# A routed expert layer, attention, and the expert layer again: the order of loads and constants in the kernel's first microseconds

### Which function is being tuned?

```python
x = x + 0.5 * moe(layernorm(x))
x = x + attention(layernorm(x))
x = x + 0.5 * moe(layernorm(x))
# moe: logits = flat @ router_w.T; two of 16 experts by logits + bias, softmax over the two;
#      each expert: (silu(x @ gate_e) * (x @ up_e)) @ down_e, hidden width 128;
#      plus a shared expert with hidden width 256: (silu(x @ sh_gate.T) * (x @ sh_up.T)) @ sh_down.T
# attention: per batch, causal self-attention (16 heads of 16) over the first 256 rows, and
#      cross-attention of the other rows to 64 rows compressed out of the first 256
```

### What was edited?

Four things are reordered, and no arithmetic is changed:

- SP issues the first two pairs of rows ahead of everything, then the router's weights, the shared gate/up weights, the bias and `shared_down`, then the other six pairs of rows. The eight DMAs of the attention weights are issued at the end of phase 0, ahead of `wq` and `expert_down`.
- POOL makes only the identity (2 of the 39 steps), then splits the router's weights and the two shared weights, then makes the other constants, then goes on with splits 2 to 18.
- PE waits at its start for 2 steps, not 39, and for all 39 ahead of phase 1. DVE makes `head_parity` ahead of phase 1. `cmask` therefore moves out of `logits`, which phase 0 uses, into `combined_rows_fifth`.
- ACT executes one silu of a single column, out of the identity, as its first instruction.

```diff
-        cmask = flat(logits[:])[:, 0:P]
+        cmask = xa_fifth[:, 0, 0:P]
@@ SP
+            for i in range(2):
+                sp.dma_start(ring[:, i], x_v[i]).then_inc(token_in[i].sem, 16)
+            sp.dma_start(rw, rw_t.rearrange("(k p) e -> p k e", p=P)).then_inc(weights_in.sem, 16)
             for m, w in enumerate((shg_t, shu_t)):
                 sp.dma_start(raw[:, m, :, :], w.rearrange("(k p) h -> p k h", p=P)).then_inc(raw_in[m].sem, 16)
-            sp.dma_start(rw, rw_t.rearrange("(k p) e -> p k e", p=P)).then_inc(weights_in.sem, 16)
...
+            def load_attention_weights():
...
-                    load_tokens(ph, range({"": 0, "T": PB}.get(before, NS), PB))
+                    load_tokens(ph, range({"": 2, "T": PB}.get(before, NS), PB))
...
                 if ph["n"] == 0:
+                    load_attention_weights()
                     k = NE + 2
@@ POOL, behind the identity
+            gp.wait_ge(weights_in.sem, 16 * 3)
+            gp.tensor_copy(rw_h, rw).then_inc(router_split.sem, 1)
+            gp.wait_ge(router_split.sem, 1)
+            gp.tensor_tensor(rw_l, rw, rw_h.bitcast(F32), ALU.subtract).then_inc(router_split.sem, 1)
...
+            split(0)
+            split(1)
             gp.memset(ones_b[:], 1.0).then_inc(consts.sem, 1)
...
-            for k in range(NE + 3):
...
+            for k in range(2, NE + 3):
+                split(k)
@@ ACT
+            act.wait_ge(gp_step.sem, 2)
+            act.activation(th[:, 0, 0:1], ident[:, 0:1], ACT.Silu)
@@ DVE
-            dve.wait_ge(gp_step.sem, GP_STEPS)
...
             for ph in phases:
+                if ph["n"] == 1:
+                    dve.wait_ge(gp_step.sem, GP_STEPS)
+                    dve.tensor_reduce(parity[:, 0:1], cmask, AX.X, ALU.add).then_inc(parity_step.sem, 1)
...
@@ PE
-            pe.wait_ge(gp_step.sem, GP_STEPS)
-            pe.wait_ge(consts.sem, 1)
+            pe.wait_ge(gp_step.sem, 2)
...
             for ph in phases:
+                if ph["n"] == 1:
+                    pe.wait_ge(gp_step.sem, GP_STEPS)
+                    pe.wait_ge(consts.sem, 1)
```

More of the change, by code:

```diff
@@ L477, in _ @@
         def _(sp):
+            for i in range(2):
+                sp.dma_start(ring[:, i], x_v[i]).then_inc(token_in[i].sem, 16)
+            sp.dma_start(rw, rw_t.rearrange("(k p) e -> p k e", p=P)).then_inc(weights_in.sem, 16)
             for m, w in enumerate((shg_t, shu_t)):
                 sp.dma_start(raw[:, m, :, :], w.rearrange("(k p) h -> p k h", p=P)).then_inc(raw_in[m].sem, 16)
-            sp.dma_start(rw, rw_t.rearrange("(k p) e -> p k e", p=P)).then_inc(weights_in.sem, 16)
             sp.dma_start(rb[:], rbias.rearrange("(a e) -> a e", a=1).broadcast_to([P, NE])).then_inc(weights_in.sem, 16)
             sp.dma_start(sd[:], shd_t.rearrange("(k p) d -> p k d", p=P)).then_inc(weights_in.sem, 16)
[L485 to L491, removed]
+            def load_attention_weights():
+                for dst, src in ((wk_s, wk), (wv_s, wv), (wo_s, wo), (w1_s, w1)):
+                    sp.dma_start(dst[:], src.rearrange("(k p) n -> p k n", p=P)).then_inc(attn_in.sem, 16)
+                sp.dma_start(w2_s[:], w2).then_inc(attn_in.sem, 16)
+                sp.dma_start(b1_s[:], b1.rearrange("(p a) -> p a", a=1)).then_inc(attn_in.sem, 16)
+                for k in range(KC):
+                    sp.dma_start(b2_s[:, k:k + 1], b2[k * P:(k + 1) * P].rearrange("(p a) -> p a", a=1))\
+                        .then_inc(attn_in.sem, 16)
             def load_rows(ph, i, s):
@@ L648, in _, with split @@
                                   pattern=[[-1, P]], channel_multiplier=1))
+            gp.wait_ge(weights_in.sem, 16 * 3)
+            gp.tensor_copy(rw_h, rw).then_inc(router_split.sem, 1)
+            gp.wait_ge(router_split.sem, 1)
+            gp.tensor_tensor(rw_l, rw, rw_h.bitcast(F32), ALU.subtract).then_inc(router_split.sem, 1)
+            loads = [1, 1] + [2] * NE + [1]
+            def split(k):
+                e = k - 2
+                gp.wait_ge(raw_in[k % 4].sem, 16 * sum(loads[k % 4:k + 1:4]))
+                hi, lo = (sg_h[:, k], sg_l[:, k]) if k < 2 else (eg_h[:, e], eg_l[:, e]) if e < NE else (wq_h[:], wq_l[:])
+                gp.tensor_copy(hi, raw[:, k % 4]).then_inc(raw_split.sem, 1)
+                gp.wait_ge(raw_split.sem, raw_split.done(k, 1))
+                gp.tensor_tensor(lo, raw[:, k % 4], hi.bitcast(F32), ALU.subtract).then_inc(raw_split.sem, 1)
+            split(0)
+            split(1)
             gp.memset(ones_b[:], 1.0).then_inc(consts.sem, 1)
@@ L1584, in attention @@
                         last_sum(ph, n, n % 2)
-            dve.wait_ge(gp_step.sem, GP_STEPS)
-            dve.tensor_reduce(parity[:, 0:1], cmask, AX.X, ALU.add).then_inc(parity_step.sem, 1)
-            dve.wait_ge(parity_step.sem, 1)
-            dve.tensor_scalar(parity[:, 1:2], parity[:, 0:1], -1.0, 1.0, ALU.mult, ALU.add).then_inc(parity_step.sem, 1)
             for ph in phases:
+                if ph["n"] == 1:
+                    dve.wait_ge(gp_step.sem, GP_STEPS)
+                    dve.tensor_reduce(parity[:, 0:1], cmask, AX.X, ALU.add).then_inc(parity_step.sem, 1)
+                    dve.wait_ge(parity_step.sem, 1)
+                    dve.tensor_scalar(parity[:, 1:2], parity[:, 0:1], -1.0, 1.0, ALU.mult, ALU.add)\
+                        .then_inc(parity_step.sem, 1)
                 if not ph["chained"]:
```

11 lines of the change are left out of this document (removed).

### Where does the old version spend its time?

The page is one execution under the profiler, slowest core; times in us unless marked ns, Lnnn a source line. Parts: engine busy times, 40 slices in busy tenths (PEclk is TensorE's granted clock), DMA queues, the critical chain, the costliest instruction groups (busy, mean ns, idle before and its releaser), DMA issues. The chain is left out here.

```text
span 1859.2 us, 35672 instructions
## 1 busy us (share of the span) xinstructions
PE 1470.4 (79%) x11274; PEld 1241.7 (67%) x11275; DVE 1063.1 (57%) x3355; ACT 614.9 (33%) x1254; POOL 842.1 (45%) x1060
## 2 busy tenths in 40 slices
PE   3988976999987889788787889699783649699760
PEld 3888876988875558655685668588552439598650
DVE  4688745644436676757765775243654666473332
ACT  2333312444433333243223332244331213244220
POOL 4545795555553200221183007655424535656636
PEclk9999987999997999899887989799777769799785
DMA  3643323556553113312231022356423551365555
GB/s 110 197 142 110 99 72 103 167 162 154 162 158 111 46 61 97 111 38 69 69 118 59 24 75 72 112 166 159 137 71 95 159 164 58 108 156 168 159 163 181
DMA packets 175219, 215.72 MB, mean 116 GB/s; under 512 B 18800, under 2 KB 156144, under 8 KB 175088
## 3 DMA queue, kind: packets, MB, share of 16 engines
q0 software_dynamic: 28416, 77.63, 16.3%
q1 hardware_dynamic: 100976, 92.32, 15.6%
q10 hardware_dynamic: 45696, 44.05, 7.3%
HBM read 119.56 MB, written 94.37 MB: 115 GB/s over the span
## 5 line engine op out<-in xcount | busy, mean ns | idle before, releaser
L778 POOL DMA_INDIRECT rows_and_results<-normalised_by_token,rows_of_slots x336 | 319.6, 951 | 227.8 <-PE bank L1608 143.2
L718 POOL DMA_INDIRECT gathered_results<-slot_results,slot x128 | 122.2, 955 | 301.4 <-DVE combined_rows L1447 229.6
L1388 DVE TENSOR_TENSOR rows_transposed_low<-bank,rows_transposed_high 128x512 fp32r<-128x512 f32 x168 | 116.0, 691 | 245.2 <-ACT rows_transposed_high L897 174.7
L1619 PE MATMUL bank<-expert_gate_up_high,rows_transposed_high 128*128 x672 | 212.9, 317 | 29.8 <-DVE rows_transposed_low L1388 14.8
L1620 PE MATMUL bank<-expert_gate_up_low,rows_transposed_high 128*128 x672 | 196.0, 292 | 3.6 <-issue 3.3
L1621 PE MATMUL bank<-expert_gate_up_high,rows_transposed_low 128*128 x672 | 194.7, 290 | 0.0
L1775 PE MATMUL bank<-expert_down,hidden_work 128*128 x672 | 187.8, 404 | 2.8 <-DVE hidden_work L1404 2.3
L793 POOL TENSOR_SCALAR keys_high<-iota,place_in_page_of_choice 128x128 fp32r<-128x128 f32 x96 | 57.7, 601 | 288.2 <-issue 225.2
L1619 PEld LDWEIGHTS bank<-expert_gate_up_high,rows_transposed_high 128*128 128x128 f32 x672 | 133.9, 199 | 46.3 <-issue 44.7
L1619 PE MATMUL bank<-rows_transposed_high,shared_gate_up_high 128*128 128x256 f32 x512 | 160.9, 314 | 1.1 <-DVE hidden_work L1121 1.1
L1620 PE MATMUL bank<-rows_transposed_low,shared_gate_up_high 128*128 128x256 f32 x512 | 154.5, 302 | 0.0
(11 more groups left out here) (275 smaller groups left out, 3700.3 us busy)
## 6 DMA issues: line engine op xcount, KB each, us to landing
slot_results<-rows_and_results ACTq DMA_DIRECT2D x168, 256.0 KB
partial_sums<-rows_and_results SPq DMA_DIRECT2D x96, 256.0 KB, 2.1
rows_and_results<-partial_sums SPq DMA_DIRECT2D x72, 256.0 KB, 2.7
normalised_by_token<-normalised_rows SPq DMA_DIRECT2D x64, 256.0 KB, 3.2
rows_and_results<-in_L_attn_hidden_states SPq DMA_DIRECT2D x32, 256.0 KB, 3.1
normalised_rows<-partial_sums SPq DMA_DIRECT2D x24, 256.0 KB
out<-normalised_rows SPq DMA_DIRECT2D x24, 256.0 KB
rows_and_results<-normalised_by_token,rows_of_slots POOLq DMA_INDIRECT x336
```

Of the source, the lines that this page charges most:

```text
L718: gp.indirect_dma_start(into[:, t, k, :], None, ys[part], bass.IndirectOffsetOnAxis(ap=slot[:, b, k, 2 * i + t:2 * i + t + 1], axis=0))\
L778: gp.indirect_dma_start(rows[:, i % NS, t, :], None, norm_d, bass.IndirectOffsetOnAxis(ap=listed[:, page:page + 1], axis=0))\
L1388: dve.tensor_tensor(flat(xt_l[:, k]), bank[k][:], flat(xt_h[:, k]).bitcast(F32), ALU.subtract)\
L1619: pe.matmul(out_, lh, rh, start=first, stop=False)
```

### How long did it take before?

| | |
|---|---|
| median of 3 runs | 1761.8 us (1752.4 to 1766.2) |
| span of the profiled execution | 1859.2 us |
| PE busy | 1470.4 us, 79% |
| DVE busy | 1063.1 us, 57% |
| POOL busy | 842.1 us, 45% |
| ACT busy | 614.9 us, 33% |
| mean granted clock of PE | 0.876 |

### Did it help?

Faster: a run takes 0.8% less time than it did.

The changed kernel takes 1747.05 us (median of 9 runs, 1739.8 to 1750.9), the kernel before 1765.4 (9 runs, 1752.4 to 1768.6). The ratio is 0.992, with a 95% interval of 0.9899 to 0.9941: 14 us, between 10 and 18. Forecast were 15.2 us and 1746.6.

The account below looks back on a forecast made before the run. PE's start was taken as bound by a serial chain from POOL's constants through DVE and ACT. Terms: 17.2 - 1.3 + 0.2 - 0.5 - 0.4 = 15.2 us off 1761.8, giving 1746.6; range 1737 to 1758.

Parts of the forecast that it names:

- What bound the start: Start of phase 0: PE waits for ACT, ACT for DVE, DVE for POOL's constants; PE idle until 27.5 us.
- The chain of the rows: Start of phase 0: row loads, statistics, layer norm and ACT's rows would allow PE's first router matmul at 12.0 us.
- The chain of the weights: Start of phase 0: `shared_down`'s landing and POOL's splits, the later chain, put the router matmul at 12.8, gaining 17.2 us.
- The stall of the second group: Phase 0, second layer norm: slowed to 5.1 us by POOL's work beside it, it stalls PE by 1.3 us.
- The table load: Phase 0, ACT: silu's second table load falls away, a gain of 0.2 us, between 0 and 1.3.
- `head_parity`, 0.5: Ahead of phase 1: DVE makes it where it has no idle time, costing 0.5 us, between 0 and 0.6.
- The attention weights at phase 1: Start of phase 1: their loads delay the store of normalised rows 4 to 5 us, mostly covered; cost 0.4 us.
- Rival C: Phase 1 pays: late store, ACT late for pair 4, PE's clock drops; gain 9 us, time 1753; chance 0.10.
- The attention weights at the start: First microseconds: removing their loads is worth nothing beyond what is counted, since nobody waited for the rows.
- The clock: Phase 0, PE: its clock rises as before, effect 0, with 4 us lost as the bad end.
- Rival D: Phase 0: PE's pause keeps its clock low for up to six pairs; 20 us slower, time 1782; chance 0.02.

Follow-up runs that it names:

- e5: The changed kernel, unchanged, measured and profiled again; ratio 0.9931 to the kernel before.
- e10: The changed kernel, unchanged, measured a third time, on the same chip as e9; 1745.2 us, ratio 0.9898 to the kernel before.
- e2: The kernel before with only SP's new order of loads, the other engines as before; ratio 1.0004 to the kernel before.
- e3: The kernel before with only the POOL, PE, DVE and ACT parts of the change, SP's loads in the old order; ratio 0.9959 to the kernel before.
- e4: The changed kernel with POOL's old order, all 39 constants and then the splits; ratio 0.9961 to the kernel before.
- e1: The kernel before, unchanged, measured again with a profile of its own; ratio 1.0011, profiled span 1764.5 us.
- e8: The changed kernel, but POOL's first split waits for the router's weights alone, and bias and `shared_down` load behind pair 4; ratio 0.9901 to the kernel before.
- e7: The changed kernel without ACT's early silu of one column; ratio 0.9919 to the kernel before.
- e6: The changed kernel with the attention weights loaded again ahead of pairs 2 to 7 of the rows; ratio 0.9918 to the kernel before.
- e9: The kernel of e8, with POOL's first split also waiting for DVE's first layer norm; 1746.2 us, ratio 0.9903 to the kernel before.

### Why was the prediction right, step by step?

The time was forecast at 1746.6 and measured at 1747.05. That the two meet within half a microsecond is luck: the forecast started from a median of 3 runs of the kernel before, 1761.8, and its 9 runs have 1765.4. At the first sums 17.3 us were gained in the profiled execution (16.6 and 16.8 in e5 and e10). The sum's terms up to there, 17.2 - 1.3 + 0.2, said 16.1; the other two, 0.5 and 0.4, lie in phase 1. Term by term:

- **What bound the start: right.** e2 against e3 and e4 shows it: with POOL, PE and DVE as before, moving the loads does nothing.
- **The chain of the rows, 12.0 forecast: 12.6, and 13.4 in e5.** The layer norm ended at 7.9 (8.1 forecast), but from ACT's first rows to the end of the low part it was 4.6 us, where the kernel before has 3.8. The step had left out that DVE takes the statistics of pairs 2 to 4 first and now waits for their rows. It didn't decide the time because the weights were as late; that is luck.
- **The chain of the weights, 12.8 forecast: 13.5,** 13.9 in e10. The term was undersized by the landing of `shared_down`, 9.06 against 8.4; the 4.4 us of splits were 4.34. So 16.4 us were gained at the router matmul in place of 17.2.
- **The stall of the second group, 1.3 us: 0, and the path to PE was misread.** The layer norm took 3.2 and not 5.1. The prediction let PE wait for the transposes of pair 2 and gave it 0.8 us to spare. The wait that ends last is the one for `logits` of pair 1, 2.7 us behind the layer norm in every profile but e4, where PE was busy longer, and there was nothing to spare: in e1 PE stood 0.77 us for it. In the profile after no stall came, because the layer norm was short and DVE began it 0.9 us sooner behind the first router matmul; in e5 PE stood the same 0.77 us as in e1. That the splits and constants can stretch it is real: the cast at 15.15 stretched a step to 0.28, in e3 a memset of 0.95 stretched one to 0.77, and in e8 the splits stretched the whole by 1.7. But beside the short constants in the profile after, two of the 17 steps grew, by 0.16 us together.
- **The table load, 0.2 forecast: 0.2 to 0.3** (e7).
- **`head_parity`, 0.5:** the instruction at 75.61 puts the next one to 76.00, 0.4 us. What it costs at the end wasn't measured.
- **The attention weights at phase 1, 0.4:** there was no wait. The profile after, around the start of phase 1 (answering to the earlier trace rows):

```profile
75.61 0.29 DVE L1601 TENSOR_REDUCE head_parity<-combined_rows_fifth 128x1 f32<-128x128 f32 x1
...
80.69 2.43 SPq L550 DMA_DIRECT2D normalised_by_token<-normalised_rows  x1
...
DMA to landing us min/median/max: 3.4/3.8/9.0
...
92.48 1.09 ACT L837 ACTIVATE normalised_rows<-rows_and_results,minus_mean_by_deviation,rstd 128x256 f32<-128x256 f32 x2 [9.17 <-DVE minus_mean_by_deviation L1254]
```

  The store landed at 80.69 + 9.0 = 89.7, 2.8 us ahead of ACT's need, where 5.7 had been spare: about half of the cover is used up. Rival C did not occur.
- **The attention weights at the start, "worth nothing beyond what is counted": the step that failed.** It held for the old order (e2), and not for the new one, where it is worth 2.4 us (e6). The sentence reasoned from who had waited before, and not from who would wait next. It doesn't show in the sum, since the weights were moved in any case.
- **The clock, taken as 0: right for the changed kernel.** PE's matmuls of 256 columns go from a start every 0.21 us to one every 0.12 at some moment (the granted clock of 13.50:19.60 in the profile after reads 1.00 although they start every 0.21 there, so the moment is read from the starts). It came 6.1 us behind the router matmul in the profile after, 5.3 in e1, 4.9 in e5, 4.4 in e9 and 6.8 in e2. This costs nothing here: e1 and e2 differ by 1.5 us in it, and their first sums stand at 44.26 and 44.27, since the later the rise, the less PE waits for DVE. Rival D's mechanism was seen at its smallest size: a second stretch of 3.4 us at 1.2 GHz in e3 and e8, 1.5 to 2 us, from pauses of under a microsecond. It never reached three pairs.

Up to the first sums the errors cancel in part: the chain of the weights was put 0.8 us too early, and the second group cost 1.3 us in the sum where it gave 0.7 back (0.5 in e10, and about nothing in e5).

Whether the 17 us last to the end, as the prediction had it, is not shown. The measured ratios of the changed kernel, 0.992, 0.9931 and 0.9898, mean 14.8 us, with intervals of 3.7 to 5.5 us to either side; the two kernels' medians in the first measurement differ by 18.3. In e4 and e5 the whole interval lies below the gain at the first sums: at most 11.1 us against 11.5, and at most 15.9 against 16.6. So a few microseconds may be given back later. The profiles don't settle it, since those of one kernel differ by as much. Counted matmul by matmul, the profile after is 16.9 us ahead of e1 at PE's 300th (71.5 us in e1) and 19.8 at the 2000th (364.2); but e2, level with e1 at the 300th, is 7.7 ahead of it at the 2000th without having gained anything at the start. In phase 2 the changed kernel has two pairs at a granted clock of 0.66 and 0.70, the same two that ran at 1.00 in the first profile of the kernel before.

### What carries over to other kernels?

Before steady work begins, write down every chain that leads to the first instruction that needs all of them: a reordering is worth only what the latest chain loses, so half of a change can be worth nothing alone (e2) and 6.8 us at the router matmul beside the other half (e3 against the changed kernel). Then do the same for the second such instruction: it may hang on another chain than the first, as PE's second router matmul does on DVE's second layer norm. When an engine is released early, ask which instruction now stands first in its program with its data not there. And starting the helper engine as early as possible isn't always first: where it holds up small dependent steps on its neighbour, letting it wait until they are done was the faster order (e9).

### What did the runs show of the hardware that was not expected?

A memset on POOL, which reads nothing, seems to have held up a DVE step as well, in one case: the one of `rstd`, an instruction with a single SBUF input and float32-sized elements, 0.77 us in e3 and ending with it. The prediction had passed on from the page of the Trainium skill (SBUF — State Buffer, section "SBUF: two separate sides") only the half on instructions with two SBUF inputs, and drew from it that memsets would not count. The same sentence also names DVE instructions in a two-port mode, which any GpSimd instruction holds up; the row agrees with that, if the step runs in such a mode, which the profile doesn't say.

The other was that pauses of 0.25 and 0.77 us in a stream of matmuls were followed by a stretch of 3.4 us at half clock in e3, and one of 0.77 in e8, while in e1, e5, e7 and e9 the same pause of 0.77, for DVE's `logits`, had no such stretch behind it, and in e6 not even 0.57 and 0.77. Which of the two happens is left open by these runs.
